# Attention values weighed in pairs of query blocks, group by group

### What is the reference?

```python
x = x + 0.5 * spectral(layernorm(x))       # sqrt((x @ cos(a))^2 + (x @ sin(b))^2)
n = layernorm(x) * g1 + b1
q, k, v = n @ wq, n @ wk, n @ wv           # 16 heads of 8; q and k are rotated (rope)
mask = (j <= i) & (i - j <= 128)           # a query sees itself and 128 keys before it
probs = softmax(where(mask, q @ k.T * scale, lowest))
h = n + (probs @ v) @ wo
x = x + h + (silu(m @ w1) * (m @ w3)) @ w2 # m = layernorm(h) * g2 + b2, hidden 352
x = x + 0.5 * spectral(layernorm(x))
```

### Which lines change?

Turned probabilities are stored by keys: for each set of 32 keys, the blocks that see it lie side by side, so that the columns of two neighbouring blocks are one contiguous run of 64. `weigh` goes by group and not by tile. Within a group, pairs of blocks of one tile share a matmul for each key set that both see; a key set that one of them sees is a matmul of 32 columns. A tile is complete once a given number of groups is weighed. The turns write with a stride, and the first group's turn is two instructions. The lists of calls of all engines are reordered with it, and two `keep_warm` matmuls after `score(2)` go.

```diff
-LAST_GROUP = tuple(max(g for g, blocks in enumerate(GROUPS) if blocks[0] < TJ * (t + 1)) for t in range(TILES))
+WEIGHED = (((0, 1), (2, 3)), ((4, 5), (6,)), ((7,), (8, 9)), ((10, 11),), ((12, 13), (14, 15)))
+COMPLETE = (1, 3, 4, 5)
...
-        prob_T = sb("prob_T", [P, QUADS, (NJ + 1) * WIN])
+        prob_T = sb("prob_T", [P, QUADS, TJ + NJ, TJ + 1, BQ])
...
+        def turned_blocks(i, blocks, key):
+            return prob_T[:, i, TJ + key, blocks[0] - key:blocks[-1] - key + 1, :].rearrange("p j c -> p (j c)")
+
+        def turned_to(quads, j, n, seen):
+            first = prob_T[:, quads, TJ + j + 1 - seen, seen - 1, :]
+            head = [first.ap[0]] + ([first.ap[1]] if len(first.ap) > 2 else [])
+            return bass.AP(first.tensor, first.offset, head + [[WIN, n], [WIN - BQ, seen], [1, BQ]])
...
             def turn2(g, i):
                 dve.wait_ge(exp_done, QUADS * g + i + 2)
-                n = layout(g)[1][-1]
-                at = GROUPS[g][0] * WIN
-                v.transpose(prob_T[:, i:i + 2, at:at + n], prob[:, i:i + 2, 0:n]).then_inc(turned, 2)
+                for m, n, cs, at in even_parts(g):
+                    ins = v.transpose(turned_to(slice(i, i + 2), GROUPS[g][m], n, cs // BQ), prob[:, i:i + 2, at:at + n * cs])
+                ins.then_inc(turned, 2)
...
-            def weigh(t, i):
-                pe.wait_ge(turned, QUADS * LAST_GROUP[t] + i + 1)
+            def weigh(g, i):
+                pe.wait_ge(turned, QUADS * g + i + 1)
...
-                blocks = range(TJ * t, TJ * (t + 1))
-                for r in range(TJ + 1):
-                    for j in blocks:
-                        key = j - TJ + r
-                        if key >= 0:
-                            part = slice(BQ * (j % TJ), BQ * (j % TJ + 1))
-                            at = FIRST_ENDS[j] - BQ * (j + 1 - key) if j < TJ else j * WIN + r * BQ
-                            ins = mm(CHAIN_BANK[t][part, VC * i:VC * (i + 1)], prob_T[:, i, at:at + BQ], v_heads[:, key, i, :],
-                                     start=(key == max(j - TJ, 0)), stop=(r == TJ), skip_group_check=True)
+                for step in range(TJ + 2):
+                    for pair in WEIGHED[g]:
+                        keys = range(max(pair[-1] - TJ, 0), pair[0] + 1)
+                        keys = [*keys, *(k for k in range(max(pair[0] - TJ, 0), pair[-1] + 1) if k not in keys)]
+                        if step < len(keys):
+                            key = keys[step]
+                            seen = [j for j in pair if j - TJ <= key <= j]
+                            part = slice(BQ * (seen[0] % TJ), BQ * (seen[-1] % TJ + 1))
+                            ins = mm(CHAIN_BANK[pair[0] // TJ][part, VC * i:VC * (i + 1)], turned_blocks(i, seen, key),
+                                     v_heads[:, key, i, :], start=(step == 0), stop=(step == len(keys) - 1), skip_group_check=True)
                 ins.then_inc(weighed, 1)
...
 # ScalarE's list
             turned_x(0)
+            turned_x(1)
             sines()
...
 # VectorE's list
             turn2(1, 0)
             turn2(1, 2)
-            normalise(0)
             maximum(2, 0)
             maximum(2, 1)
             maximum(2, 2)
             maximum(2, 3)
+            normalise(0)
...
 # TensorE's list, the middle
-            values(2)
-            score(2)
-            keep_warm(1, TURN_BANK)
-            mask(3, 0)
-            attn_T(0)
-            keep_warm(1, TURN_BANK)
-            shift(2, 0)
-            shift(2, 1)
-            project_out(0)
+            score(2)
+            weigh(0, 3)
+            weigh(1, 0)
+            weigh(1, 1)
+            shift(2, 0)
+            weigh(1, 2)
+            shift(2, 1)
+            mask(3, 0)
             shift(2, 2)
+            weigh(1, 3)
             shift(2, 3)
```

More of the change, by code:

```diff
@@ L322, in _ @@
             power(2)
+            ones_columns()
             norm1(2)
             rope_both()
+            residual_input(0)
             rope_one(0)
-            ones_columns()
             rope_one(1)
-            residual_input(0)
             norm2(0)
@@ L333, in _ @@
             residual_input(3)
+            gate(0)
             residual_sum(0)
             residual_sum(1)
-            gate(0)
+            gate(1)
             residual_sum(2)
+            power_2(0)
             residual_sum(3)
-            gate(1)
-            power_2(0)
             power_2(1)
@@ L427, in den_ln @@
             def den_ln(t):
-                act.wait_ge(weighed, QUADS * (t + 1))
+                act.wait_ge(weighed, QUADS * COMPLETE[t])
                 oT = CHAIN_BANK[t][:, 0:HEADS * (HD + 1)].rearrange("p (h e) -> p h e", h=HEADS)
@@ L495, in _ @@
             x_ln(0)
-            turned_x(1)
             x_exp(0)
@@ L500, in _ @@
             mag_exp(0)
+            x_ln(1)
             turned_x(2)
-            x_ln(1)
             square(1)
             yn_ln(0)
-            x_exp(1)
             yn_exp(0)
             mag_ln(1)
+            x_exp(1)
             mag_exp(1)
@@ L510, in _ @@
             normedT(0)
-            x_ln(2)
             yn_ln(1)
@@ L514, in _ @@
             mag_ln(2)
+            x_ln(2)
             mag_exp(2)
@@ L520, in _ @@
             split_heads(0, 2)
+            y_ln(0)
             yn_ln(2)
             yn_exp(2)
-            y_ln(0)
             spread_values(0, 0)
             exp(0, 0)
+            y_exp(0)
             exp(0, 1)
@@ L534, in _ @@
             spread_values(0, 1)
-            y_exp(0)
             spread_values(0, 2)
@@ L539, in _ @@
             split_heads(2, 1)
+            split_heads(2, 2)
             exp(1, 0)
-            split_heads(2, 2)
             exp(1, 1)
+            split_heads(2, 3)
             exp(1, 2)
             exp(1, 3)
-            split_heads(2, 3)
+            y_ln(1)
+            y_ln(2)
+            spread_values(1, 0)
+            spread_values(1, 1)
             den_ln(0)
-            spread_values(1, 0)
+            spread_values(1, 2)
+            exp(2, 0)
             den_exp(0)
-            attn_T(0)
-            y_ln(1)
-            exp(2, 0)
-            y_exp(1)
             exp(2, 1)
             exp(2, 2)
-            y_ln(2)
+            y_exp(1)
             exp(2, 3)
-            spread_values(1, 1)
-            spread_values(1, 2)
-            h_ln(0)
+            attn_T(0)
             spread_values(1, 3)
-            den_ln(1)
-            den_exp(1)
-            h_exp(0)
             exp(3, 0)
             exp(3, 1)
+            exp(3, 2)
+            den_ln(1)
+            h_ln(0)
+            exp(3, 3)
+            h_exp(0)
+            den_exp(1)
             y_exp(2)
-            exp(3, 2)
-            exp(3, 3)
+            normed2T(0)
             attn_T(1)
-            normed2T(0)
+            den_ln(2)
             exp(4, 0)
-            den_ln(2)
             den_exp(2)
             exp(4, 1)
+            exp(4, 2)
             h_ln(1)
             h_exp(1)
-            exp(4, 2)
             attn_T(2)
@@ L581, in _ @@
             sigmoid_exp(0)
+            sigmoid_ln(0)
+            sigmoid_out(0)
             h_ln(2)
+            attn_T(3)
             h_exp(2)
-            sigmoid_ln(0)
-            attn_T(3)
-            sigmoid_out(0)
+            sigmoid_exp(1)
             normed2T(2)
-            sigmoid_exp(1)
             h_ln(3)
@@ L597, in _ @@
             sigmoid_out(2)
+            turned_x2(0)
             sigmoid_exp(3)
-            turned_x2(0)
+            x2_exp(0)
             sigmoid_ln(3)
+            turned_x2(1)
             sigmoid_out(3)
             square_2(0)
-            turned_x2(1)
-            x2_exp(0)
-            turned_x2(2)
             x2_ln(1)
             mag2_ln(0)
+            square_2(1)
+            mag2_exp(0)
             x2_exp(1)
             x2_ln(2)
-            mag2_exp(0)
-            square_2(1)
+            turned_x2(2)
+            mag2_ln(1)
             turned_x2(3)
-            x2_ln(3)
+            mag2_exp(1)
             x2_exp(2)
             square_2(2)
-            mag2_ln(1)
+            x2_ln(3)
             square_2(3)
             mag2_ln(2)
-            mag2_exp(1)
+            x2_exp(3)
             mag2_exp(2)
             mag2_ln(3)
-            x2_exp(3)
             mag2_exp(3)
@@ L722, in turn @@
                 dve.wait_ge(exp_done, QUADS * g + i + 1)
-                n = layout(g)[1][-1]
-                at = GROUPS[g][0] * WIN
-                v.transpose(prob_T[:, i, at:at + n], prob[:, i, 0:n]).then_inc(turned, 1)
+                for m, n, cs, at in even_parts(g):
+                    ins = v.transpose(turned_to(i, GROUPS[g][m], n, cs // BQ), prob[:, i, at:at + n * cs])
+                ins.then_inc(turned, 1)
             def turn2(g, i):
                 dve.wait_ge(exp_done, QUADS * g + i + 2)
-                n = layout(g)[1][-1]
-                at = GROUPS[g][0] * WIN
```

(150 more changed lines are left out.)

### Where does the old version spend its time?

The page is one execution under the profiler, slowest core; times in us unless marked ns, Lnnn a source line. Parts: engine busy times, 40 slices in busy tenths (PEclk is TensorE's granted clock), DMA queues, the critical chain, the costliest instruction groups (busy, mean ns, idle before and its releaser), DMA issues.

```text
span 61.9 us, 2451 instructions; the slowest of 8 cores (60.8 to 61.9 us)
## 1 busy us (share of the span) xinstructions
PE 51.3 (83%) x1018; PEld 37.3 (60%) x1018; DVE 46.9 (76%) x127; ACT 44.7 (72%) x134; POOL 17.4 (28%) x38
## 2 busy tenths in 40 slices
PE   0798869496999799999899899869999999999100
PEld 0233636175877586694579467669797989864000
DVE  1229318659799889979999999957989897886540
ACT  2503998999459999782993991329489799889930
POOL 5700042130292080630000590003921942023000
PEclk9999999999999999999999999999999999999985
DMA  0576979300000000000000000000000000000112
GB/s 0 98 234 109 175 215 369 138 0 0 16 0 0 0 0 16 0 0 11 0 0 0 11 0 11 0 0 11 0 0 11 0 11 0 0 0 0 42 58 69
DMA packets 1722, 2.48 MB, mean 40 GB/s; under 512 B 176, under 2 KB 1200, under 8 KB 1712
## 3 DMA queue, kind: packets, MB, share of 16 engines
q1 hardware_dynamic: 1568, 2.07, 12.6%
q10 hardware_dynamic: 144, 0.26, 1.6%
HBM read 2.07 MB, written 0.26 MB: 38 GB/s over the span
## 4 chain that ended last, share of the span: by engine, by line
PE 48%; ACT 22%; DVE 15%; DMA 6%; issue 4%; ACTq 0%; DVEq 0%
PE ps L1026 8%; PE ps L994 7%; PE ps L1005 7%; DVE nmax L718 6%; ACT mag L346 6%; DMA raw<-angles 6%; PE ps L1047 5%; PE ps L1055 4%; DVE prob_T L732 4%; PE ps L940 4%; PE ps L1061 4%; ACT sq L346 3%; ACT rstd L346 3%; ACT ln_var L346 2%; PE ps L953 2%
## 5 line engine op out<-in xcount | busy, mean ns | idle before, releaser
L346 ACT ACTIVATE prob<-ps 128x480 f32<-128x480 f32 (+1 forms) x20 | 11.0, 552 | 3.0 <-PE ps L1005 2.7
L718 DVE TENSOR_REDUCE nmax<-ps 128x3 fp32r<-128x480 f32 (+2 forms) x24 | 11.6, 547 | 0.6 <-PE ps L994 0.5
L1005 PE MATMUL ps<-nmax,ident_r 128*128 128x480 f32 (+2 forms) x24 | 9.1, 414 | 0.5
L732 DVE STREAM_TRANSPOSE prob_T<-prob 128x960 f32<-128x960 f32 x7 | 8.2, 1175 | 0.7 <-ACT prob L346 0.6
L1026 PE MATMUL ps<-v_heads,prob_T 128*32 128x36 f32 x560 | 7.6, 202 | 0.7 <-issue 0.7
L1026 PEld LDWEIGHTS ps<-v_heads,prob_T 128*32 128x32 f32 x560 | 6.3, 110 | 2.5 <-issue 2.0
L890 PE MATMUL ps<-ident_b 128*128 128x512 bf16 x14 | 5.9, 505 | 1.9 <-POOL ident_b L250 1.9
L346 ACT ACTIVATE ln_var<-mv,const_col 128x1 f32<-128x1 f32 (+1 forms) x17 | 4.9, 290 | 1.9 <-DVE mv L639 1.9
L994 PE MATMUL ps<-rope,q_heads 32*128 32x160 f32 (+4 forms) x128 | 5.6, 304 | 0.4 <-ACT q_heads L346 0.3
L1005 PEld LDWEIGHTS ps<-nmax,ident_r 128*128 128x128 f32 x24 | 4.1, 188 | 2.8 <-DVE nmax L718 2.0
L940 PE MATMUL ps<-n1T,qkv_sb 128*128 128x128 f32 (+1 forms) x24 | 4.6, 327 | 1.2 <-ACT n1T L346 1.2
(11 more groups left out here) (100 smaller groups left out, 110.0 us busy)
## 6 DMA issues: line engine op xcount, KB each, us to landing
late_sb<-late SPq DMA_DIRECT2D x1, 640.0 KB, 7.2
cos_sin<-tables SPq DMA_DIRECT2D x1, 512.0 KB, 6.1
qkv_sb<-qkv SPq DMA_DIRECT2D x1, 358.0 KB, 3.8
raw<-angles ACTq DMA_DIRECT2D x1, 256.0 KB, 3.5
out<-x SPq DMA_DIRECT2D x4, 64.0 KB, 1.6
xt<-x SPq DMA_DIRECT2D x2, 64.0 KB, 3.3
xt<-x SPq DMA_DIRECT2D x1, 128.0 KB, 3.6
```

Of the source, the lines that this page charges most:

```text
L346: return nc.scalar.activation(*a, **k)
L718: ins = v.tensor_reduce(nmax[:, g, i, m:m + n], src, AX, ALU.max, negate=True)
L732: v.transpose(prob_T[:, i:i + 2, at:at + n], prob[:, i:i + 2, 0:n]).then_inc(turned, 2)
L1005: ins = mm(dst, ident_r[:, :], nmax[:, g, i, m:m + n].unsqueeze(2).to_broadcast([P, n, cs]), start=False, stop=True, skip_group_check=True)
```

### What were the times without the change?

| what | value |
|---|---|
| time, median of 3 runs | 63.41 us (63.29 to 63.57) |
| profiled execution: its own time | 63.65 us |
| its span, slowest core | 61.9 us (cores 60.8 to 61.9) |
| busy TensorE / VectorE / ScalarE / GpSimd | 51.3 / 46.9 / 44.7 / 17.4 us |
| TensorE busy in 21-28, 28-35, 35-45, 45-54 us | 6.78, 6.72, 9.19, 8.89 us |
| VectorE busy in the same stretches | 6.42, 6.83, 8.89, 7.68 us |
| granted TensorE clock in the same stretches | 1.00 throughout |
| weighing matmuls: passes, busy | 560, 7.6 us |

### What happened to the run time?

New time over old: 1.482, so slower.

The changed kernel takes 93.9 us where the kernel before takes 63.3 us: a ratio of 1.482, with a 95% interval of 1.476 to 1.487. (The plain median of its six executions is 94.87 us; in three of them one die ran at a lower clock than the other, and the ratio leaves those out.)

A forecast was written before the change was run, and what follows sets the result against it. No single engine bounds throughout: VectorE's maxima and turns around 28 to 35 us, then mostly TensorE. Gains of 0.4, half of 0.72 and 0.4 us, less 0.2 and 0.3, gave 0.7 us less: 62.7 us, between 61.8 and 63.9.

The forecast's parts named there:

- Fewer passes are no saving in proportion: In the weighing on TensorE: going from 560 to 368 passes was not expected to save time in proportion.
- The pass of the 64-column operand: In the weighing: 31 ns a pass, two together, about 16 ns each; all weighing 6.9 us after, 4.7 us before.
- The strongest way to end slower: Loads of 64 columns don't hide and dearer weighing delays scores: about 1 us net lost, 64.4 us; slower had chance 0.25.
- Weighing by group costs strips: In the weighing of blocks 4 to 6, moved ahead: 28 steps a quad against 19, 0.3 us of it showing.
- the eight weighing calls that remain: After 35 us, two groups instead of two tiles: 3.0 us against 3.2, with gaps between calls 0.4 us less.
- The gains of the lists: Copy leaving the front's chain and scaling no longer ahead of group 2's maxima: together 0.4 us saved.
- the copy of 0.17 us: In the front's chain of waits: this copy leaves the chain, part of a 0.4 us gain.
- group 2's maxima 0.29 us earlier: On VectorE: a scaling of 0.29 us no longer stands ahead of these maxima, part of a 0.4 us gain.
- the first group's second turn instruction: In the first group's turns: two instructions each, a cost of 0.2 us.
- The idle 0.72 us inside the weighing: On TensorE inside the weighing: this idle time may go with the shorter program; half was counted as saved.

### Why was the prediction wrong?

It forecast 62.7 us, 0.7 us faster; the kernel took 93.9 us. The main cause is the order of widths inside the weighing: the matmuls alternate between 64 and 32 stationary columns, 80 times inside the calls. At full clock the next pass then starts 130 to 156 ns after the one before, where two passes of one width on the same strips start 58 ns (64 columns) or 33 ns (32 columns) apart. With the very same matmuls sorted by width, 20 changes are left, the clock stays at full, and the kernel takes 72.5 us: 21.4 of the 30.5 us. By the price of a change measured with one group left mixed (0.12 us at full clock), 60 changes are about 7 us. The remaining 14 us of that step, by subtraction, are the clock, which stood at 0.50 from 35 to 65 us in the changed kernel and at 1.00 throughout in the sorted one. In the kernel with one group left mixed, the cores' spans differ by about 0.4 us for each us at half clock; by that, as an estimate, the 37 us at half clock of the changed kernel's profiled core are worth 15 us.

Point by point:

- Fewer passes are no saving in proportion. This step held, and it is what the result shows most plainly: 368 passes took 32.1 us, 560 took 7.4.
- The pass of the 64-column operand was put at 31 ns on its strips, two pairs of strips at a time, and the whole weighing at 6.9 us. This is the step that failed: the weighing took 32.1 us. The estimate left out that a pass of another width, also on other strips, starts only 130 to 156 ns after the one before, and it had no term for TensorE's clock. And the size was wrong even without changes of width: on one pair of strips the passes start 58 ns apart, while passes of 32 columns on one strip start 33 ns apart, so for the narrow operand the estimate was good. In the trace the next load of 64 columns starts some 30 ns after the pass before it on the pair of strips, and its own pass 28 ns after that load: load and pass take turns. The next load of 32 columns starts 3 ns after the pass before it on the same strip. With all matmuls on 64 columns the kernel took 70.4 us, with all on 32 columns 65.2 us.
- The strongest way to end slower was named as 64-column loads that don't hide, at 64.4 us. The mechanism was right and is the second cause; its term was mis-sized: it measured 5.2 us where 1 us net was allowed.
- Weighing by group costs strips: 28 steps a quad of heads instead of 19 were counted, 2.2 us of TensorE, of which 0.3 us was to show. The growth came out: with 32 columns only, the weighing grew from 7.4 to 9.3 us (4.7 and 6.9 us were estimated). But that kernel is 1.8 us slower than the one before. About 0.6 us of it shows where the moved weighing lies: from group 2's scores to group 3's, with five weighing calls between them that were not there before, it takes 4.84 us instead of 4.25 (medians of the cores). Where the rest is lost no run shows, as the new turns and lists are in that kernel too, and after 36 us its chain of waits goes largely through ScalarE and VectorE.
- After 35 us the eight weighing calls that remain were to take 3.0 us instead of 3.2. Sorted by width, at full clock, they took 6.3 us; before, 3.8 us without an idle stretch among them. The pass of 64 columns is mis-sized here too.
- The gains of the lists (0.4 us) can't be seen. In the changed kernel group 0's scores start at 15.8 us instead of 15.4 (medians of the cores), although the copy of 0.17 us no longer stands in the chain ahead of them. VectorE, which was to reach group 2's maxima 0.29 us earlier, waited 2.23 us there for the scores. What the first group's second turn instruction costs (0.2 us were counted) was not measured apart.
- The idle 0.72 us inside the weighing was half counted on. In the kernel before, such a stretch of 0.4 to 0.7 us stands on three of the eight cores, and in the one on 32 columns, again 560 passes, on one (0.63 us); the kernels with 368 or 336 passes have none. With a term of 0.35 us it could not have saved the sum.

Inside the weighing the trace of before holds no change of width, since every pass there has 32 columns. It did show 9 ns from pass to pass on four strips, and that this rests on overlap; the question to put was what ends the overlap. The edges of the weighing could have answered it: each of the nine times that a pass of 128 columns follows one of the weighing's 32, it starts 128 to 133 ns later, while the passes of the values, of 32 columns too, that come between follow within 21 ns. Here the Trainium skill has the rule, on its page "TensorEngine Tiling (Array Packing)", under Tiling Modes, Key Properties: "Changing tiling mode (not just tile) drains the TensorE". This trace agrees: a 64-column pass followed by a 32-column one takes 156 ns from start to start, also where the two are on different strips.

What stays open: the price of a change was measured at full clock in one group (0.12 us), and what the half clock costs was worked out by subtraction and from the cores of one run; the clock was not held up by other means while the changes stayed in. Nor was it tried why loads of 64 columns take turns with the passes while those of 32 nearly hide, or where the kernel on 32 columns loses most of its 1.8 us.

### What carries over to other kernels?

Count the changes of operand width in the order in which TensorE gets its matmuls, not only the matmuls: one sort of a list was worth 21 us of 94 here. The trace that you have may already price them, as it did here with 130 ns beside 9. A wider stationary operand is worth its name only if its load hides; time the load and the pass on one strip before halving the number of instructions. And where TensorE's rows say busy all the time but each pass takes many times its columns, look at the granted clock of that stretch beside it: with one group's calls mixed, 14 us of other work behind them ran at half clock as well.

### What did the runs show of the hardware?

- A change of the stationary operand's width costs 0.12 us at full clock (1.87 against 1.03 us for 22 passes with 8 changes and with 1). From 64 to 32 columns it takes 156 ns from start to start, and it is the same whether or not the two matmuls share a strip.
- The granted clock fell from 1.00 to 0.50, the level of 1.2 GHz, in a stretch in which TensorE was never idle by the profile: from 28 to 35 us it was busy 7.00 of 7 us with 93 passes, where 208 stood before. With one group mixed it fell during the third of four calls, and it was at 0.50 until about 62 us, through 14 us of other work as well. Sorted by width, the same matmuls kept it at 1.00.
- At half clock a group's scores took 1.92 instead of 1.03 us, but a mixed weighing call only 2.75 instead of 1.87 us: part of what a change of width costs does not go with that clock.
- fp32 passes of 36 columns start 58 ns apart on a pair of strips with 64 stationary columns, and 33 ns apart on a strip with 32. The next load starts 30 ns after the pass before it with 64 columns, and 3 ns after it with 32.
